# An attention block over 32 images: two probability tiles transposed by one VectorE instruction

## The chip, the cores and the metric

One core of one Trainium2 chip runs the whole program. The metric is the device time of one execution in microseconds (us), the median of three runs for the kernel before. All data are float32; matmul operands are split into a high and a low part in the fp32r format and multiplied in three passes.

## What is computed

```python
mean = jnp.mean(x, axis=(0, 2, 3), keepdims=True)          # x: (32, 128, 32, 32)
var = jnp.var(x, axis=(0, 2, 3), keepdims=True)
t = (x - mean) * jax.lax.rsqrt(var + EPS)
t = t * gamma[None, :, None, None] + beta[None, :, None, None]
t = t.reshape(B, C, H * W).transpose(0, 2, 1)
kqv = t @ W_kqv.T + b_kqv
q, k, v = jnp.split(kqv, 3, axis=-1)
s = jnp.einsum('bnc,bmc->bnm', q, k) / scale
attn = jax.nn.softmax(s, axis=-1)
o = jnp.einsum('bnm,bmc->bnc', attn, v)
o = o @ W_proj.T + b_proj
o = o.transpose(0, 2, 1).reshape(B, C, H, W)
return o + x
```

Batch statistics per channel, then for each of 32 images attention of 1024 tokens over 1024 tokens with 128 channels, a projection, and the input added.

## The kernel before

**Opening.** All 32 images are loaded once for the statistics (VectorE, L442) while TensorE multiplies the weights together; about the first 57 us. The weights, an identity matrix, two intermediate matrices and the statistics each have a tensor of their own.

**Steps.** The rest goes in steps of one tile: 128 tokens of one image against all its 1024. An image is 8 tiles, here called steps 0 to 7 of the image; the code runs pairs of images (16 steps), the first and the last pair written out, the fourteen between in a loop. Each engine has its own program in which a step's work stands in a fixed order, with semaphores between the engines. Four tiles make a group; the group, not the tile, is moved, multiplied by the values and scaled.

A tile's way: TensorE makes its scores (six matmuls, `score_tile`, L611 to L613) in one of two PSUM buffers, as soon as the exponentials two tiles earlier are done. VectorE takes the negated row maximum (`row_max`, L484). ScalarE writes the exponentials to `probs` (L347), two slots by tile parity. VectorE transposes them in blocks of 32x32 into `turned` (`turn_blocks`, L495), in the step after the tile's own and behind that step's row maximum. When the four tiles of a group are there, SyncE issues 16 DMAs (`move`, L192, four for each of four slabs) that carry the blocks across partitions to `pt_raw`. In the steps 7 to 10 after the group's first tile ScalarE casts one slab per step to `pt_high` (L340), ahead of that step's exponentials, and GpSimd subtracts to `pt_low` (L245). From step 11 on TensorE does six of the group's 24 value matmuls per step (L634) behind the step's scores; the first of them waits for all four casts of the group. VectorE then scales and adds (`scale_values` L508, `output` L516) in step 15.

Between these stand, once per image and at fixed steps: ScalarE centres the next image at steps 1 and 2, behind the exponentials (L312), casts it at 3, and takes the high part of each projection; TensorE projects values at steps 3 and 4 (L596) and keys at 5 and 6 (L589 to L591); VectorE takes low parts at steps 4 and 5 (`v_low`, L479), 6 and 2 (`y_low`, L474). Scaling falls to steps 3 and 7.

VectorE's order in a step is row maximum, scaling if any, transposition of the tile before, low part if any. The transposition of a group's first tile also waits until all moves of the group two before have landed, since `turned` has two buffers:

```python
if t == 0:
    for a in range(BLOCKS):
        after(dve, moved[a], (group - 1) * MOVE_COUNT)
dve.wait_ge(exp_ready, tile + 1)
```

Of the kernel before, what the change touches and what calls it, by code (L numbers as in the profile page):

```python
# [10 lines left out]
P = 128  # L11
BATCHES, CHANNELS, TOKENS = 32, 128, 32 * 32
BANK = 512
EPS = 1e-5
TILES = TOKENS // P
GROUP = BANK // P
# [3 lines left out]
PAIR = 2 * TILES  # L20
PAIRS = BATCHES // 2
PAIR_GROUPS = PAIR // GROUP
# [7 lines left out]
BLOCKS = P // BLOCK  # L30
# [2 lines left out]
Y_STEPS, Y_HIGH_STEPS, Y_LOW_STEPS = (5, 6), (6, 7), (6, 2)  # L33
SMALL = 8
INVERSES = 16
PROBS = 2
XSLOTS = 4
STAT_SLOTS, STAT_BATCHES = 8, 1
STAT_ROUNDS = BATCHES // (STAT_SLOTS * STAT_BATCHES)
# [1 line left out]
SIX = 6  # L41


def after(engine, semaphore, count):

    if not isinstance(count, int) or count > 0:
        engine.wait_ge(semaphore, count)
# [11 lines left out]
def attention_program(nc, x, gamma, beta, w_kqv, b_kqv, w_proj, b_proj, inverses, out):  # L59
# [6 lines left out]
    with ExitStack() as ctx:  # L66
        sb = lambda name, shape, dt=F32: ctx.enter_context(nc.sbuf_tensor(name, shape, dt))
# [1 line left out]
        sem = lambda name: ctx.enter_context(nc.semaphore(name))  # L69


        w_in = sb("w_in", [P, 3, CHANNELS])
        wp_in = sb("wp_in", [P, CHANNELS])
        col_in = sb("col_in", [P, len(columns_in)])
        gamma_c, beta_c, bp_c, bq_c, bv_c = (col_in[:, k:k + 1] for k in range(len(columns_in)))
        ident = sb("ident", [P, P])
        wp_t = sb("wp_t", [P, CHANNELS])
        a_raw = sb("a_raw", [P, CHANNELS])
        a_scaled = sb("a_scaled", [P, CHANNELS])
        a_high = sb("a_high", [P, CHANNELS], F32R)  # L80
        a_low = sb("a_low", [P, CHANNELS], F32R)
        v_weight = sb("v_weight", [P, CHANNELS])
        y_bias = sb("y_bias", [P, 1])
        out_bias = sb("out_bias", [P, 1])
        stats = sb("stats", [P, BATCHES * TOKENS // BANK * SIX])
        moments = sb("moments", [P, 2])
        bn = sb("bn", [P, 9])
        neg_mean, var_eps, root, r0, newton, r1, gain, offset, unread = (bn[:, k:k + 1] for k in range(9))
# [7 lines left out]
        y_low = sb("y_low", [P, 2, TOKENS], F32R)  # L96
        v_high = sb("v_high", [P, 2, TILES * CHANNELS], F32R)
        v_low = sb("v_low", [P, 2, TILES * CHANNELS], F32R)
        probs = sb("probs", [P, PROBS, TOKENS])
        turned = sb("turned", [P, 2, BLOCKS, TILES, GROUP, BLOCK])  # L100
        pt_raw = sb("pt_raw", [P, BLOCKS, TILES * P])
        pt_high = sb("pt_high", [P, 2, BLOCKS, TILES, P], F32R)
# [38 lines left out]
        exp_ready = sem("exp_ready")  # L141
        turned_ready = sem("turned_ready")
# [14 lines left out]
        def x_slot(pair, parity):  # L157

            return ((pair % 2) * 2 + parity) * TOKENS
# [10 lines left out]
        @block.sync  # L170
        def _(sp):
            def stat_load(rnd, k):
                first = (rnd * STAT_SLOTS + k) * STAT_BATCHES
                sp.dma_start(stat_in[:, k, :].rearrange("p (b t) -> p b t", b=STAT_BATCHES),
                             x_v[:, bass.ds(first, STAT_BATCHES), :]).then_inc(stat_in_ready[k], 16)

            def load(pair, parity):
                sp.dma_start(x_in[:, bass.ds(x_slot(pair, parity), TOKENS)],
                             x_v[:, bass.ds(2 * pair + parity, 1), :].rearrange("p b t -> p (b t)"),
                             ).then_inc(x_ready[parity], 16)  # L180

            def move(group, buf, a):

                if a == 0:

                    sp.wait_ge(turned_ready, (group + 1) * GROUP)
                    sp.sem_inc(sp_waits)

                after(sp, pt_low_ready, (group - 1) * BLOCKS + a + 1 if not isinstance(group, int) or group else 0)

                for q in (0, 2, 1, 3):
                    sp.dma_start(pt_raw[q * BLOCK:(q + 1) * BLOCK, a, :],  # L192
                                 turned[a * BLOCK:(a + 1) * BLOCK, buf, q].rearrange("p m t i -> p (m t i)"),
                                 ).then_inc(moved[a], 16)

            def moves(group, buf):
                for a in range(BLOCKS):
                    move(group, buf, a)

            for rnd in range(STAT_ROUNDS):  # L200
                for k in range(STAT_SLOTS):
                    if rnd:

                        sp.wait_ge(stat_in_used, (rnd - 1) * STAT_SLOTS + (k + 1))
                    stat_load(rnd, k)
            load(0, 0)
            load(0, 1)

            sp.wait_ge(x_ready[0], 16)
            load(1, 0)  # L210
            sp.wait_ge(x_ready[1], 16)
            load(1, 1)

            for g in range(PAIR_GROUPS):
                moves(g, g % 2)
            with sp.Fori(1, PAIRS) as pair:
                for g in range(PAIR_GROUPS):
                    moves(pair * PAIR_GROUPS + g, g % 2)

            for parity in range(2):  # L220
                sp.wait_ge(out_stored[parity], 16 * PAIRS)
# [48 lines left out]
        def _(act):  # L270
# [30 lines left out]
            for h in range(BANKS):  # L301
                s = slice(h * BANK, (h + 1) * BANK)
# [36 lines left out]
                act.wait_ge(moved[a], group * MOVE_COUNT + MOVE_COUNT)  # L339
                nc.scalar.copy(pt_high[:, buf, a].rearrange("p m i -> p (m i)"), pt_raw[:, a, :]).then_inc(pt_high_ready, 1)  # L340

            def exponentials(tile, j):
                act.wait_ge(max_ready, tile + 1)

                after(act, turned_ready, tile - 1)
                s = j % SMALL
                nc.scalar.activation(probs[:, j % PROBS, :], scores[j % 2][:, :], ACT.Exp, bias=neg_max[:, s:s + 1],  # L347
                                     scale=1.0, accum_out=row_sum[:, s:s + 1]).then_inc(exp_ready, 1)
# [54 lines left out]
            def compute(pair, j, last):  # L403
                batch, parity, r = pair * 2, j // TILES, j % TILES
                for a in range(BLOCKS):
                    event = lagged(pair, j, SLAB_LAG + a)
                    if event:
                        slab_high_part(event[0] * PAIR_GROUPS + event[1], event[1] % 2, a)
                if j >= PAIR:
                    return  # L410
                if r in V_HIGH_STEPS:
                    proj_high_part(batch + parity, BANKS + V_HIGH_STEPS.index(r), parity)
                if not (last and parity):
                    if r == HIGH_STEP:
                        u_high_part(batch + (parity + 1), 1 - parity)
                    if r in Y_HIGH_STEPS:
                        proj_high_part(batch + (parity + 1), Y_HIGH_STEPS.index(r), 1 - parity)
                exponentials(pair * PAIR + j, j)
                if r in CENTRE_STEPS and not (last and parity):
                    centre(*((pair, 1) if parity == 0 else (pair + 1, 0)), CENTRE_STEPS.index(r))  # L420

# [12 lines left out]
        def _(dve):  # L434
# [52 lines left out]
            def turn_blocks(tile, group, j):  # L487

                buf, t = j // GROUP % 2, j % GROUP
                if t == 0:  # L490

                    for a in range(BLOCKS):
                        after(dve, moved[a], (group - 1) * MOVE_COUNT)
                dve.wait_ge(exp_ready, tile + 1)
                nc.vector.transpose(turned[:, buf, :, :, t, :].rearrange("p q m i -> p m q i"),  # L495
                                    probs[:, j % PROBS, :].rearrange("p (m q j) -> p m q j", m=TILES, q=BLOCKS),
                                    ).then_inc(turned_ready, 1)
                if t == GROUP - 1:
                    first = j - t
                    nc.vector.reciprocal(inv_sum[:, first % INVERSES:first % INVERSES + GROUP],  # L500
                                         row_sum[:, first % SMALL:first % SMALL + GROUP]).then_inc(inv_ready, 1)
# [17 lines left out]
            def step(pair, j, first=False, last=False):  # L519
                batch, parity, r = pair * 2, j // TILES, j % TILES  # L520
                if j < PAIR:
                    row_max(pair * PAIR + j, j)
                event = lagged(pair, j, OUT_LAG)
                if event:
                    scale_values(event[0] * PAIR_GROUPS + event[1], event[1])
                    output(event[0] * PAIR_GROUPS + event[1], event[0], event[1] // GROUPS, event[1] % GROUPS)

                if j > 0:
                    if j <= PAIR:
                        turn_blocks(pair * PAIR + (j - 1), pair * PAIR_GROUPS + (j - 1) // GROUP, j - 1)  # L530
                elif not first:
                    turn_blocks((pair - 1) * PAIR + (PAIR - 1), (pair - 1) * PAIR_GROUPS + (PAIR_GROUPS - 1), PAIR - 1)
                if j < PAIR:
                    if r in V_LOW_STEPS:
                        proj_low_part(batch + parity, BANKS + V_LOW_STEPS.index(r), parity)
                    if r == Y_LOW_STEPS[1] and not (first and j == r):
                        proj_low_part(batch + parity, 1, parity)
                    if not (last and parity):
                        if r == Y_LOW_STEPS[0]:
                            proj_low_part(batch + (parity + 1), 0, 1 - parity)  # L540


            for h in range(BANKS):
                s = slice(h * BANK, (h + 1) * BANK)
# [138 lines left out]
```

## Time and profile before

| what | value |
|---|---|
| median of three runs | 895.87 us (895.09 to 899.44) |
| profiled execution | 895.03 us, span of its instructions 893.2 us |
| mean granted TensorE clock | 0.993 |
| TensorE matmul busy | 820.2 us, 92% |
| VectorE busy | 803.2 us, 90% |
| ScalarE busy | 702.0 us, 79% |
| GpSimd busy | 689.4 us, 77% |

The busy times are of one profiled execution, of which 1.8 us lie outside the span. A matmul's end is modelled in the profile, and neighbours overlap, so the starts are what is read: in an unbroken run a 512-column matmul starts every 0.23 us. On VectorE and ScalarE too an instruction starts a little before the one ahead of it has ended, so the price of an instruction in a full queue is the distance from its start to the next start.

### The profile page before, as it was taken

How to read it: one execution, taken by the hardware profiler on the slowest of the kernel's cores; microseconds unless marked ns; L12 is line 12 of the kernel's file. 1: busy time of each engine (PE TensorE's matmuls, PEld its weight loads, DVE VectorE, ACT ScalarE, POOL GpSimd, SP SyncE). 2: the span in 40 equal slices, each digit the busy share in tenths (PEclk: the TensorE clock that was granted, in tenths of full speed). 3: DMA queues.
4: the chain of work that ended last, by engine and by line, in shares of the span. 5: the costliest groups of instructions: out<-in, count | busy, mean ns of one | idle time of the engine just before them, and what ended most of it. 6: DMA issues, size and time to landing. Idle time of an engine off the chain costs nothing.

```text
span 893.2 us, 14702 instructions
## 1 busy us (share of the span) xinstructions
PE 820.2 (92%) x3789; PEld 673.4 (75%) x3789; DVE 803.2 (90%) x908; ACT 702.0 (79%) x1005; POOL 689.4 (77%) x325
## 2 busy tenths in 40 slices
PE   1048999999999999999999999999999999999984
PEld 1035888888888888888887878888888888887863
DVE  6979999999999999999989899999999999998961
ACT  1048888988888888988888888888888898887861
POOL 0005989888888888888888888888888889887884
PEclk9999999999999999999999999999999999999998
DMA  9936789888889899988888988889988888898783
GB/s 337 410 111 159 190 227 246 231 221 231 232 223 234 217 233 240 227 226 226 236 226 221 225 224 228 226 221 218 239 226 227 232 233 220 233 233 225 197 224 111
DMA packets 82683, 201.94 MB, mean 226 GB/s; under 512 B 28912, under 2 KB 29424, under 8 KB 82672
## 3 DMA queue, kind: packets, MB, share of 16 engines
q1 hardware_dynamic: 54336, 153.16, 65.8%
q10 hardware_dynamic: 28336, 48.64, 19.4%
q8 instruction: 6, 0.10, 0.0%
q14 instruction: 5, 0.04, 0.0%
HBM read 50.60 MB, written 16.91 MB: 76 GB/s over the span
## 4 chain that ended last, share of the span: by engine, by line
PE 59%; DVE 12%; issue 8%; POOL 7%; SPq 6%; DMA 6%; ACT 1%; DVEq 0%; POOLq 0%; ACTq 0%
PE value_sums L634 26%; PE scores L611 9%; PE scores L612 8%; PE scores L613 8%; POOL pt_low L245 6%; SPq L192 6%; DMA pt_raw<-turned 5%; PE projected L596 4%; DVE neg_max L484 4%; DVE turned L495 3%; DVE stats L442 2%; PE projected L589 1%; PE projected L590 1%; PE projected L591 1%; DMA turned<-in_x 1%
## 5 line engine op out<-in xcount | busy, mean ns | idle before, releaser
L245 POOL TENSOR_TENSOR pt_low<-pt_raw,pt_high 128x1024 fp32r<-128x1024 f32 x256 | 613.8, 2410 | 126.2 <-ACT pt_high L340 125.7
L347 ACT ACTIVATE probs<-scores,neg_max 128x1024 f32<-128x1024 f32 x256 | 286.1, 1118 | 88.3 <-DVE neg_max L484 85.3
L495 DVE STREAM_TRANSPOSE turned<-probs 128x1024 f32<-128x1024 f32 x256 | 315.0, 1231 | 27.5 <-DMA pt_raw<-turned 27.4
L484 DVE TENSOR_REDUCE neg_max<-scores 128x1 f32<-128x1024 f32 x256 | 307.4, 1201 | 15.7 <-PE scores L613 15.1
L340 ACT CAST pt_high<-pt_raw 128x1024 fp32r<-128x1024 f32 x256 | 267.2, 1044 | 41.9 <-DMA pt_raw<-turned 40.1
L611 PE MATMUL scores<-u_high,y_high 128*128 128x512 f32 x512 | 207.2, 405 | 5.3 <-ACT probs L347 4.1
L612 PE MATMUL scores<-u_low,y_high 128*128 128x512 f32 x512 | 200.8, 392 | 0.0
L613 PE MATMUL scores<-u_high,y_low 128*128 128x512 f32 x512 | 200.0, 391 | 0.0
L634 PE MATMUL value_sums<-pt_high,v_high 128*128 128x512 f32 x512 | 141.1, 399 | 10.5 <-ACT pt_high L340 10.3
L634 PE MATMUL value_sums<-pt_high,v_low 128*128 128x512 f32 x512 | 137.7, 392 | 0.0
L634 PE MATMUL value_sums<-pt_low,v_high 128*128 128x512 f32 x512 | 136.6, 390 | 0.0
L634 PEld LDWEIGHTS value_sums<-pt_high,v_high 128*128 128x128 f32 x512 | 96.1, 191 | 37.1 <-ACT pt_high L340 11.1
L235 POOL TENSOR_TENSOR u_low<-u,u_high 128x512 fp32r<-128x512 f32 x62 | 80.2, 1294 | 51.2 <-ACT u_high L318 51.2
L611 PEld LDWEIGHTS scores<-u_high,y_high 128*128 128x128 f32 x512 | 96.6, 189 | 30.3 <-ACT probs L347 10.0
L634 PEld LDWEIGHTS value_sums<-pt_high,v_low 128*128 128x128 f32 x512 | 97.3, 190 | 20.6
L613 PEld LDWEIGHTS scores<-u_high,y_low 128*128 128x128 f32 x512 | 96.3, 188 | 21.1
L634 PEld LDWEIGHTS value_sums<-pt_low,v_high 128*128 128x128 f32 x512 | 96.1, 188 | 20.4
L612 PEld LDWEIGHTS scores<-u_low,y_high 128*128 128x128 f32 x512 | 96.5, 189 | 17.2
L596 PEld LDWEIGHTS projected<-v_weight,u 128*128 128x128 f32 x512 | 66.9, 191 | 5.1
L596 PE MATMUL projected<-v_weight,u 128*128 128x128 f32 x512 | 67.3, 274 | 0.0
L508 DVE TENSOR_TENSOR value_sums<-value_sums,inv_rows 128x512 f32<-128x512 f32 x64 | 44.1, 689 | 20.8 <-PE value_sums L634 20.8
L589 PE MATMUL projected<-u_high,a_high 128*128 128x512 f32 x64 | 26.3, 410 | 36.3 <-DVE u_low L546 34.9
(61 smaller groups left out, 508.3 us busy)
## 6 DMA issues: line engine op xcount, KB each, us to landing
pt_raw<-turned SPq DMA_DIRECT2D x1024, 128.0 KB, 3.3
turned<-in_x SPq DMA_DIRECT2D x32, 512.0 KB, 8.8
inv_rows<-inverses ACTq DMA_DIRECT2D x64, 256.0 KB, 4.0
out_dram<-x_in ACTq DMA_DIRECT2D x32, 512.0 KB, 2.8
x_in<-in_x ACTq DMA_DIRECT2D x28, 512.0 KB, 7.2
x_in<-in_x SPq DMA_DIRECT2D x4, 512.0 KB, 7.1
inverses<-inv_sum ACTq DMA_DIRECT2D x64, 2.0 KB, 2.3
w_in<-in_w_kqv ACTq DMA_DIRECT2D x1, 192.0 KB, 4.3
```

The costliest lines, as they stand in the source:

```text
L192: sp.dma_start(pt_raw[q * BLOCK:(q + 1) * BLOCK, a, :], turned[a * BLOCK:(a + 1) * BLOCK, buf, q].rearrange("p m t i -> p (m t i)"),).then ...
L235: nc.gpsimd.tensor_tensor(u_low[:, buf, s], u[:, buf, s], u_high[:, buf, s].bitcast(F32), ALU.subtract).then_inc(u_low_ready, 1)
L245: nc.gpsimd.tensor_tensor(slab(pt_low[:, buf, a]), pt_raw[:, a, :], slab(pt_high[:, buf, a]).bitcast(F32), ALU.subtract).then_inc(pt_low_r ...
L340: nc.scalar.copy(pt_high[:, buf, a].rearrange("p m i -> p (m i)"), pt_raw[:, a, :]).then_inc(pt_high_ready, 1)
L347: nc.scalar.activation(probs[:, j % PROBS, :], scores[j % 2][:, :], ACT.Exp, bias=neg_max[:, s:s + 1], scale=1.0, accum_out=row_sum[:, s:s ...
L484: nc.vector.tensor_reduce(neg_max[:, j % SMALL:j % SMALL + 1], scores[j % 2][:, :], axis=AX.X, op=ALU.max, negate=True).then_inc(max_ready, 1)
L495: nc.vector.transpose(turned[:, buf, :, :, t, :].rearrange("p q m i -> p m q i"), probs[:, j % PROBS, :].rearrange("p (m q j) -> p m q j", ...
L596: done = nc.tensor.matmul(bank[:, t * CHANNELS:(t + 1) * CHANNELS], u[:, buf, token:token + P], v_weight[:, :], start=True, stop=True)
L611: nc.tensor.matmul(o, y_high[:, buf, rows], u_high[:, buf, s], start=True, stop=False)
L612: nc.tensor.matmul(o, y_high[:, buf, rows], u_low[:, buf, s], start=False, stop=False)
L613: done = nc.tensor.matmul(o, y_low[:, buf, rows], u_high[:, buf, s], start=False, stop=True)
L634: done = nc.tensor.matmul(value_sums[g % 2][:, :], v[:, vbuf, t * CHANNELS:(t + 1) * CHANNELS], pt[:, buf, :, t, :], start=(n == 0), stop= ...
```

## The change

`probs` grows from two slots to four, used in turn by the tile's number modulo four. The second half of it is also where the opening's weights, identity, intermediate matrices and statistics lie; they are dead when the third tile's exponentials are written there. `turn_blocks` runs in every second step and transposes the two tiles before with one instruction over 128x2048 elements; it waits for the exponentials of the second of them. The output goes to the same places in `turned` as before, so the source is one run of 2048 elements and the destination has one more stride. Counters that count transpositions count couples.

```diff
-PROBS = 2
+PROBS = 4
...
+        probs = sb("probs", [P, PROBS, TOKENS])
+        spare = probs[:, 2:PROBS, :].rearrange("p s n -> p (s n)")
+        w_in = spare[:, 0:3 * CHANNELS].rearrange("p (k c) -> p k c", k=3)
+        wp_in, ident, wp_t, a_raw, a_scaled = (spare[:, k * CHANNELS:(k + 1) * CHANNELS] for k in range(3, 8))
+        stats = spare[:, TOKENS:TOKENS + BATCHES * TOKENS // BANK * SIX]
...
-                    sp.wait_ge(turned_ready, (group + 1) * GROUP)
+                    sp.wait_ge(turned_ready, (group + 1) * (GROUP // 2))
...
-            def exponentials(tile, j):
+            def exponentials(tile, couple, j):
                 act.wait_ge(max_ready, tile + 1)
...
-                after(act, turned_ready, tile - 1)
+                after(act, turned_ready, couple - 1)
...
-                exponentials(pair * PAIR + j, j)
+                exponentials(pair * PAIR + j, pair * TILES + j // 2, j)
...
-                dve.wait_ge(exp_ready, tile + 1)
-                nc.vector.transpose(turned[:, buf, :, :, t, :].rearrange("p q m i -> p m q i"),
-                                    probs[:, j % PROBS, :].rearrange("p (m q j) -> p m q j", m=TILES, q=BLOCKS),
+                dve.wait_ge(exp_ready, tile + 2)
+                nc.vector.transpose(turned[:, buf, :, :, t:t + 2, :].rearrange("p q m t i -> p t m q i"),
+                                    probs[:, j % PROBS:j % PROBS + 2, :].rearrange("p t (m q j) -> p t m q j", m=TILES, q=BLOCKS),
                                     ).then_inc(turned_ready, 1)
-                if t == GROUP - 1:
+                if t == GROUP - 2:
...
-                    if j <= PAIR:
-                        turn_blocks(pair * PAIR + (j - 1), pair * PAIR_GROUPS + (j - 1) // GROUP, j - 1)
+                    if j <= PAIR and j % 2 == 0:
+                        turn_blocks(pair * PAIR + (j - 2), pair * PAIR_GROUPS + (j - 2) // GROUP, j - 2)
                 elif not first:
-                    turn_blocks((pair - 1) * PAIR + (PAIR - 1), (pair - 1) * PAIR_GROUPS + (PAIR_GROUPS - 1), PAIR - 1)
+                    turn_blocks((pair - 1) * PAIR + (PAIR - 2), (pair - 1) * PAIR_GROUPS + (PAIR_GROUPS - 1), PAIR - 2)
```

## Rows read from the trace of the kernel before

**Rows 1.** The page: busy time, share of the span and instructions of each engine

```profile
PE 820.2 (92%) x3789; PEld 673.4 (75%) x3789; DVE 803.2 (90%) x908; ACT 702.0 (79%) x1005; POOL 689.4 (77%) x325
```

**Rows 2.** Chain that ended last, around 314 to 339: start us, us, what

```profile
313.79 0.89 PE projected L596 x8
...
338.82 0.89 PE projected L596 x8
```

**Rows 3.** Timeline of TensorE, first value projections of two images: start us, us, instruction

```profile
87.33 1.05 PE L596 MATMUL projected<-v_weight,u 128*128 128x128 f32 x8
...
846.59 1.05 PE L596 MATMUL projected<-v_weight,u 128*128 128x128 f32 x8
```

**Rows 4.** Who waited for whom: us in total, times, longest us

```profile
DVE turned L495 <- DMA pt_raw<-turned: 27.4, 28, 2.2
```

**Rows 5.** Groups by line: busy us, mean ns, idle before

```profile
L495 DVE STREAM_TRANSPOSE turned<-probs 128x1024 f32<-128x1024 f32 x256 | 315.0, 1231 | 27.5 <-DMA pt_raw<-turned 27.4
```

**Rows 6.** Timeline of VectorE from an image's step 6 to the next one's step 1

```profile
247.18 1.23 DVE L484 TENSOR_REDUCE neg_max<-scores 128x1 f32<-128x1024 f32 x1
248.32 1.23 DVE L495 STREAM_TRANSPOSE turned<-probs 128x1024 f32<-128x1024 f32 x1
249.48 0.71 DVE L474 SCALAR_TENSOR_TENSOR y_low<-projected,y_bias,y_high 128x512 fp32r<-128x512 f32 x1
...
251.76 0.69 DVE L508 TENSOR_TENSOR value_sums<-value_sums,inv_rows 128x512 f32<-128x512 f32 x1
...
253.34 1.24 DVE L495 STREAM_TRANSPOSE turned<-probs 128x1024 f32<-128x1024 f32 x1
...
256.76 0.14 DVE L500 RECIPROCAL inv_sum<-row_sum 128x4 f32<-128x4 f32 x1
256.81 1.19 DVE L484 TENSOR_REDUCE neg_max<-scores 128x1 f32<-128x1024 f32 x1
```

**Rows 7.** Timeline of ScalarE, step 1, and the same cast in a later image

```profile
258.04 1.12 ACT L347 ACTIVATE probs<-scores,neg_max 128x1024 f32<-128x1024 f32 x1
...
259.14 0.80 ACT L312 ACTIVATE u<-x_in,bn 128x512 f32 x1
...
259.85 1.03 ACT L340 CAST pt_high<-pt_raw 128x1024 fp32r<-128x1024 f32 x1
...
513.43 1.04 ACT L340 CAST pt_high<-pt_raw 128x1024 fp32r<-128x1024 f32 x1
```

**Rows 8.** Timeline of TensorE in the same two images: step 6, then step 3's values

```profile
246.76 0.39 PE L613 MATMUL scores<-u_high,y_low 128*128 128x512 f32 x1
...
261.34 1.55 PE L634 MATMUL value_sums<-pt_high,v_high 128*128 128x512 f32 x6
...
514.72 1.65 PE L634 MATMUL value_sums<-pt_high,v_high 128*128 128x512 f32 x6 [0.19 <-ACT pt_high L340]
```

**Rows 9.** Timeline of VectorE in the first image: steps 1 to 3, 6 and 7

```profile
62.23 1.23 DVE L495 STREAM_TRANSPOSE turned<-probs 128x1024 f32<-128x1024 f32 x1
...
63.91 1.22 DVE L484 TENSOR_REDUCE neg_max<-scores 128x1 f32<-128x1024 f32 x1 [0.45 <-PE scores L613]
...
66.21 1.18 DVE L484 TENSOR_REDUCE neg_max<-scores 128x1 f32<-128x1024 f32 x1
...
76.50 0.70 DVE L474 SCALAR_TENSOR_TENSOR y_low<-projected,y_bias,y_high 128x512 fp32r<-128x512 f32 x1
77.13 1.20 DVE L484 TENSOR_REDUCE neg_max<-scores 128x1 f32<-128x1024 f32 x1
```

**Rows 10.** Timeline of TensorE there: first scores of the second image

```profile
77.35 0.47 PE L611 MATMUL scores<-u_high,y_high 128*128 128x512 f32 x1 [0.65 <-DVE y_low L474]
```

**Rows 11.** Timeline of VectorE, the last image's last transpositions

```profile
855.52 1.25 DVE L495 STREAM_TRANSPOSE turned<-probs 128x1024 f32<-128x1024 f32 x1 [1.61 <-DMA pt_raw<-turned]
...
862.04 2.36 DVE L495 STREAM_TRANSPOSE turned<-probs 128x1024 f32<-128x1024 f32 x2
```

**Rows 12.** Timeline of SyncE's DMA issues, first move of the last group

```profile
864.57 0.51 SPq L192 DMA_DIRECT2D pt_raw<-turned  x1
```

More of the change, by code:

```diff
@@ L69, in attention_program @@
         sem = lambda name: ctx.enter_context(nc.semaphore(name))
-        w_in = sb("w_in", [P, 3, CHANNELS])
-        wp_in = sb("wp_in", [P, CHANNELS])
+        probs = sb("probs", [P, PROBS, TOKENS])
[3 more added lines that the diff above has]
+        stats = spare[:, TOKENS:TOKENS + BATCHES * TOKENS // BANK * SIX]
         col_in = sb("col_in", [P, len(columns_in)])
         gamma_c, beta_c, bp_c, bq_c, bv_c = (col_in[:, k:k + 1] for k in range(len(columns_in)))
[L76 to L79, printed above, removed]
         a_high = sb("a_high", [P, CHANNELS], F32R)
@@ L84, in attention_program @@
         out_bias = sb("out_bias", [P, 1])
-        stats = sb("stats", [P, BATCHES * TOKENS // BANK * SIX])
         moments = sb("moments", [P, 2])
@@ L98, in attention_program @@
         v_low = sb("v_low", [P, 2, TILES * CHANNELS], F32R)
-        probs = sb("probs", [P, PROBS, TOKENS])
         turned = sb("turned", [P, 2, BLOCKS, TILES, GROUP, BLOCK])
```

## The prediction

> **What bounds the kernel now.** I read the busy times first. TensorE is busy 92% of the span and VectorE 90% [rows 1]; both shares include an opening in which TensorE has little to do, so the shares don't say which of the two sets the pace. The chain that ended last does: in the middle of the run it is TensorE alone, and the distance from one image's first value projection to the next one's is 313.79 to 338.82, 25.03 us [rows 2]. That is TensorE without a gap. Over the whole middle, the same instruction stands at 87.33 and 30 images later at 846.59 [rows 3]: 759.26 / 30 = 25.31 us per image. So TensorE loses 0.28 us an image, 8.4 us in all, to waits that come irregularly. Whatever the change saves on VectorE can win at most these 8.4 us in the middle; what it delays can cost without limit. Then I followed, in the timelines of the three engines, one image in which nothing waits, to find which VectorE instruction is next to delay TensorE [rows 6 to 8].
>
> **The price of the double transposition.** One takes 1231 ns [rows 5], and from its start to VectorE's next start it is 248.32 to 249.48, 1.16 us [rows 6]. No row has 128x2048. If joining saves nothing it is 2 x 1.16 = 2.32 us. At most it saves one instruction's whole fixed part, for which the nearest row is the reciprocal of four elements, 0.14 us [rows 6]: 2.18. In a full queue that reciprocal holds the engine for only 0.05 (256.76 to 256.81), which would give 2.27. I take 2.25, the middle of the two ends. A gain of 0.07 per couple is 128 x 0.07 = 9 us of VectorE time, off the path as far as VectorE is not the bound.
>
> **What is moved, and the path that it meets.** The sum of VectorE's work hardly changes, its order does. At steps 0, 2, 4, 6 stand both transpositions, at 1, 3, 5, 7 none. A row maximum can't start before its scores exist, so the time that VectorE has free in an odd step can't be used ahead, and the step behind an even one is late. I rework rows 6 from step 6. Its row maximum starts as soon as TensorE lets it: the last score matmul starts at 246.76 [rows 8], the maximum 0.42 later at 247.18, so nothing saved earlier makes it earlier.
>
> - 247.18 + 1.14 (to the next start) = 248.32, double transposition + 2.25 = 250.57, where y_low starts (before: 249.48).
> - y_low to a row maximum behind it is 76.50 to 77.13, 0.63 [rows 9]: step 7's maximum at 251.20, + 1.14 = 252.34 scaling; scaling and output up to the next start 251.76 to 253.34, 1.58: 253.92.
> - Step 0's maximum: from 253.34 to 256.76 lie two transpositions and it, so 3.42 - 2.32 = 1.10: 255.02. Double transposition: 257.27; reciprocal 0.05: step 1's maximum at 257.32. Before it was at 256.81, so it is 0.51 late.
>
> Queued behind it on ScalarE, in order, are step 1's exponentials (256.81 to 258.04, + 1.23), the centring of the next image (+ 1.10), and the fourth cast of a group (259.14 to 259.85, + 0.71) [rows 6, 7]. The cast so starts at 257.32 + 3.04 = 260.36. TensorE's first value matmul at step 3 waits for it. How soon after the cast it can start is seen where TensorE did wait for it: 513.43 to 514.72, 1.29 [rows 7, 8]. So the matmul comes at 261.65; before it stood at 261.34, with 0.20 to spare. That is 0.31 late. A matmul after a wait also runs up again: six of them take 1.65 against 1.55 [rows 8], 0.10 more. Since step 6's row maximum follows TensorE, the delay comes again every image: 25.03 + 0.41 = 25.44.
>
> How that stands to the 25.31 of before: the irregular waits are largely of the same place (the wait for the cast in rows 8 is one of them), and a step 1 that is later by 0.51 anyway hides a cast or a landing that is late by less. I count them as absorbed: 30 x (25.44 - 25.31) = +3.9 us. Ends: at 2.18 the loop is shorter by 2 x 0.07, 25.30, +0; at 2.32 it is 25.58, +8.1.
>
> The Trainium skill has the rule for this (Perfetto Trace Analysis, Optimizing Scalar/DVE Operations): larger operations pay if the engine is saturated, and if it isn't but causes bubbles on another, breaking instructions up lets work finish sooner. Here VectorE is the second kind of engine, by rows 1 and 2, so the rule speaks against the change. The skill's Vector Engine (DVE) Microarchitecture Reference, Measured stream behaviour on trn2, puts the fixed part at about 75 ns per instruction after overlap; by that the couple would be an estimated 2.32 - 0.075 = 2.245, and the sum the same to 0.3 us.
>
> **The first image.** There TensorE waits for VectorE and ScalarE, since no value matmuls fill its time. Tile 0's transposition ran at 62.23, in a gap that VectorE otherwise spends waiting for scores (the maximum at 63.91 waits 0.45 even so) [rows 9]. Now both come behind that maximum: 63.91 + 1.14 + 2.25 = 67.30 for the next one, which stood at 66.21, 1.09 late. At step 6 y_low, 76.50, comes behind a double instead of a single, another 1.09; the second image's first scores, 77.35, wait for it [rows 9, 10]. The couple at the second image's step 0 adds the same once more. One such passage, 1.1, is the lower end, three, 3.3, the upper; waits in between take up part of it, and I take 2.5.
>
> **The end.** Transposition 252 waits 1.61 us for its DMA, and the last row maxima queue behind it. The last two transpositions run 862.04 to 864.40, and the last group's first move is issued at 864.57, right behind [rows 11, 12]. Now the wait comes one step later, behind one more maximum: up to 1.6 won, and 1.1 lost as the double goes before the last maximum. I take -0.5 (0 to -1.6).
>
> **At nothing.** Four slots: the exponentials never waited for theirs, as the transposition that frees a slot precedes the maximum that they also wait for. The wait for the second tile's exponentials: these start 1.23 after that tile's maximum and take 1.10 (258.04 to 259.14) [rows 7], 2.33; ahead of the couple's transposition lie that maximum and the next, 2.2 to 2.3, and at most steps scaling or a low part too, so at most some tenths are waited at step 2, where VectorE has just waited for TensorE. The group is complete at the same even step as before, so the 16 moves are issued within half a us of their old time; casts wait for them on ScalarE, and TensorE only for the fourth. The opening's tensors are moved, not worked on differently.
>
> **Sum.** 895.0 (profiled) + 3.9 + 2.5 - 0.5 = 900.9, which is + 5.9. The profiled execution lies 0.84 under the median; on the median 895.9 + 5.9 = 901.8, rounded to 902.
>
> **Rivals.**
> - *VectorE was the brake, and the change wins.* The transposition of a group's first tile waited 27.4 us in 28 places for moves to land [rows 4]; it now comes a step later, when they have landed, and 9 us of fixed parts go. If that is what caused TensorE's irregular waits, all 8.4 go: 895.9 - 8.4 + 2.5 - 0.5 = 889.5. It decides if step 1's row maximum comes less than 0.2 late, the spare time of rows 7 and 8. For it: VectorE at 90% and those 27.4 us. The Trainium skill's grouping rule (Perfetto Trace Analysis, Optimizing Scalar/DVE Operations) would have it so if VectorE counted as saturated. Against: the maximum at 247.18 waits for TensorE, and from there the reckoning leaves no choice. 13%.
> - *The middle stays as it is*: the 0.31 falls into time that the irregular waits took already, and nothing else moves: 895.9 + 2.5 - 0.5 = 897.9. For: the mean of before already holds 0.28. 25%.
> - *Joining saves nothing, or irregular waits stay beside the regular one.* At 2.32 it is +8.1 in the middle, 895.9 + 8.1 + 2.0 = 906.0; with half of the irregular waits on top (4) 910. 17%.
> - *Forecast*, 898.5 to 906: 45%.
>
> **How the numbers follow.** About 0.5%, 4.5 us, is what a measurement of this kernel can tell from no change: the bounds are 891.4 and 900.4. Faster: the first rival, 13%. Same: the second, and the quarter of the forecast's share below 900.4: 36%. Slower: 51%. The range leaves out the first rival and what lies beyond the third: 894 to 910.
>
> **What would show it.** After: 128 transpositions of 128x2048 at 2.25 to 2.35 us each; the time in VectorE's queue up to the next start near 2.25. TensorE's period per image regular at about 25.4 instead of 25.03 to 26; its longest wait in the middle is that of the step-3 value matmul for the cast L340, in nearly every image. Transpositions waiting for DMA well under 27 us. First scores of the second image near 79.4 instead of 77.35. Wrong if the period stays at 25.03, if that wait isn't regular, or if step 1's row maximum isn't late against TensorE.

## The result, and the profile after

The changed kernel takes 901.37 us (median of 22 runs, 900.15 to 903.75), the kernel before 897.12 us (22 runs, 890.51 to 902.54). The ratio is 1.0059, with a 95% interval of 1.0044 to 1.0073: slower, by 5.3 us as the ratio has it and by 4.25 as the two medians have it. Beside the 902 forecast the size fits; the more telling thing is that the runs of before spread over 12 us and those of after over 3.6. The profiled execution of after has a span of 899.4 us, 6.2 more than that of before: 0.2 up to the first image's first value projection, 2.7 from there to the second image's, 3.4 over the 30 images of the middle, and 0.1 less behind them.

The busy times of the changed kernel: VectorE has 128 instructions fewer and 6 us less work than in [rows 1], and the kernel is slower.

```profile
PE 821.4 (91%) x3789; PEld 672.3 (75%) x3789; DVE 796.9 (89%) x780; ACT 697.6 (78%) x1005; POOL 689.8 (77%) x325
```

TensorE's timeline of after, the rows that answer to [rows 3]: 852.91 - 90.25 = 762.66 us for 30 images, 25.42 us each against 25.31. That is + 3.4 us in the middle. The second image's first value projection comes 2.92 us later than at 87.33; the first scores of all, at 57.37 before and 57.72 after, account for 0.35 of it.

```profile
90.25 0.94 PE L593 MATMUL projected<-v_weight,u 128*128 128x128 f32 x7
...
852.91 1.05 PE L593 MATMUL projected<-v_weight,u 128*128 128x128 f32 x8
```

The groups by line, the row that answers to [rows 5]: two tiles take 2301 ns instead of 2 x 1231, and the wait for landings is all but gone.

```profile
L492 DVE STREAM_TRANSPOSE turned<-probs 128x2048 f32<-128x2048 f32 x128 | 294.6, 2301 | 1.0 <-ACT probs L344 0.5 <-DMA pt_raw<-turned 0.3
```

VectorE's timeline of after, from step 6 of an image to step 1 of the next, answers to [rows 6]. Step 6's maximum waits for scores (1.26 us idle). The double transposition holds the queue 253.25 to 255.48, 2.23 us; y_low comes behind it; step 0's second one, 259.94 to 262.17, stands ahead of step 1's maximum. From step 6's maximum to step 1's it is 262.23 - 252.11 = 10.12 us. In [rows 6] it was 9.63.

```profile
252.11 1.23 DVE L481 TENSOR_REDUCE neg_max<-scores 128x1 f32<-128x1024 f32 x1 [1.26 <-PE scores L610]
253.25 2.30 DVE L492 STREAM_TRANSPOSE turned<-probs 128x2048 f32<-128x2048 f32 x1
255.48 0.71 DVE L471 SCALAR_TENSOR_TENSOR y_low<-projected,y_bias,y_high 128x512 fp32r<-128x512 f32 x1
256.11 1.21 DVE L481 TENSOR_REDUCE neg_max<-scores 128x1 f32<-128x1024 f32 x1
...
259.94 2.30 DVE L492 STREAM_TRANSPOSE turned<-probs 128x2048 f32<-128x2048 f32 x1
262.17 0.14 DVE L497 RECIPROCAL inv_sum<-row_sum 128x4 f32<-128x4 f32 x1
262.23 1.19 DVE L481 TENSOR_REDUCE neg_max<-scores 128x1 f32<-128x1024 f32 x1
```

ScalarE's timeline of after, step 1 of that image (as [rows 7]): exponentials, centring, fourth cast, one directly behind the other.

```profile
263.45 1.12 ACT L344 ACTIVATE probs<-scores,neg_max 128x1024 f32<-128x1024 f32 x1 [0.97 <-DVE neg_max L481]
...
264.55 0.81 ACT L309 ACTIVATE u<-x_in,bn 128x512 f32 x1
...
265.26 1.04 ACT L337 CAST pt_high<-pt_raw 128x1024 fp32r<-128x1024 f32 x1
```

TensorE's timeline of after at the same place (as [rows 8]): the last score matmul starts at 266.00, the next would start 0.23 later, and the value matmul starts at 266.55, 1.29 after the cast. It waits 0.32 us, and it and the five behind it then take 1.65. Of the 30 images of the middle 29 have this wait, 0.23 or 0.31 long in most of them by turns.

```profile
266.00 0.39 PE L610 MATMUL scores<-u_high,y_low 128*128 128x512 f32 x1
266.55 1.65 PE L631 MATMUL value_sums<-pt_high,v_high 128*128 128x512 f32 x6 [0.15 <-issue]
```

The waits of after name it only in part. Weight loading stands ahead of the matmul, and its idle time is put down to "issue", 28 times 0.5 us: in the image shown the cast ended at 265.26 + 1.04 = 266.30, and the weight load began only at 266.54, when the profile shows nothing left to wait for. A reader who looked only for the cast's name would miss it.

```profile
DVE neg_max L481 <- PE scores L610: 53.4, 66, 1.6
...
PEld value_sums L631 <- issue: 14.5, 28, 0.6
```

The first image (as [rows 9, 10]), VectorE and then TensorE: no transposition until 65.24, the maximum behind it at 67.47 instead of 66.21, y_low at 78.70 instead of 76.50, and the second image's first scores 2.17 us idle for it, at 79.55 instead of 77.35.

```profile
65.24 2.30 DVE L492 STREAM_TRANSPOSE turned<-probs 128x2048 f32<-128x2048 f32 x1
67.47 2.32 DVE L481 TENSOR_REDUCE neg_max<-scores 128x1 f32<-128x1024 f32 x2
...
78.70 0.71 DVE L471 SCALAR_TENSOR_TENSOR y_low<-projected,y_bias,y_high 128x512 fp32r<-128x512 f32 x1
```

```profile
79.55 0.47 PE L608 MATMUL scores<-u_high,y_high 128*128 128x512 f32 x1 [2.17 <-DVE y_low L471]
```

### The profile page after: what moved, and what is told of

Its sections match the earlier page's. It is cut to its first block, busy times and chain, and to the rows that moved or that the text cites. A ratio compares the mean times of both kernels' runs of the same rounds, so it can differ in the third digit from the quotient of the medians.

```text
span 899.4 us, 14572 instructions
## 1 busy us (share of the span) xinstructions
PE 821.4 (91%) x3789; PEld 672.3 (75%) x3789; DVE 796.9 (89%) x780; ACT 697.6 (78%) x1005; POOL 689.8 (77%) x325
## 4 chain that ended last, share of the span: by engine, by line
PE 83%; DVE 6%; issue 3%; DMA 3%; SPq 3%; ACT 1%; POOL 0%; ACTq 0%; DVEq 0%
PE value_sums L631 36%; PE scores L608 12%; PE scores L609 12%; PE scores L610 12%; PE projected L593 6%; SPq L189 2%; DVE probs L439 2%; DMA pt_raw<-turned 2%; DVE turned L492 2%; PE projected L586 2%; PE projected L587 2%; PE projected L588 2%; DVE neg_max L481 1%; DMA turned<-in_x 1%; ACT probs L344 0%
## 5 line engine op out<-in xcount | busy, mean ns | idle before, releaser
L492 DVE STREAM_TRANSPOSE turned<-probs 128x2048 f32<-128x2048 f32 x128 | 294.6, 2301 | 1.0 <-ACT probs L344 0.5
L631 PEld LDWEIGHTS value_sums<-pt_high,v_high 128*128 128x128 f32 x512 | 94.7, 190 | 45.1 <-issue 14.5
```

The source lines that it names most:

```text
L492: nc.vector.transpose(turned[:, buf, :, :, t:t + 2, :].rearrange("p q m t i -> p t m q i"), probs[:, j % PROBS:j % PROBS + 2, :].rearrange ...
L631: done = nc.tensor.matmul(value_sums[g % 2][:, :], v[:, vbuf, t * CHANNELS:(t + 1) * CHANNELS], pt[:, buf, :, t, :], start=(n == 0), stop= ...
```

## The experiments

The theory, called the order theory in the expectations: the sum of VectorE's work is not what costs; the couples at steps 6 and 0 make step 1's row maximum late against TensorE, and behind it stand exponentials, centring, fourth cast and the step-3 value matmul. The rivals: the long instruction or the late groups cost wherever they stand (the price theory); or the layout costs; or the change only makes late landings worse. Every ratio is to the kernel before, run on the same chip beside it. Its median there, in the second column, differs by up to 6.6 us from chip to chip, so times in us can be compared only between kernels run beside the same one, and ratios of different chips only roughly. "Period" is the distance of the second and the last image's first value projections, over 30, in the profiled execution.

| kernel | before beside it, us | ratio to before (95%) | period, us |
|---|---|---|---|
| before | - | 1 | 25.31 |
| after | 897.12 | 1.0059 (1.0044 to 1.0073) | 25.42 |
| couples for tiles 0 to 3 alone | 899.56 | 0.9980 (0.9962 to 0.9997) | 25.33 |
| couples for tiles 4 to 7 alone | 899.56 | 1.0025 (1.0008 to 1.0042) | 25.44 |
| four slots, single | 896.02 | 0.9992 (0.9972 to 1.0012) | 25.39 |
| after, first image single | 896.02 | 1.0023 (1.0003 to 1.0043) | 25.47 |
| before, small load | 892.96 | 0.9941 (0.9918 to 0.9963) | 25.07 |
| after, small load | 892.96 | 1.0086 (1.0062 to 1.0110) | 25.40 |
| after, centring ahead at step 1 | 899.56 | 1.0132 (1.0104 to 1.0160) | 25.73 |
| the same with small load | 896.02 | 1.0018 (0.9997 to 1.0040) | 25.26 |
| before, centring ahead at step 1 | 899.56 | 0.9967 (0.9943 to 0.9992) | 25.38 |
| after, centring at steps 0 and 2 | 896.02 | 1.0045 (1.0025 to 1.0066) | 25.48 |
| after, three repairs | 892.96 | 1.0040 (1.0022 to 1.0057) | 25.31 |
| before, load in halves | 892.96 | 0.9968 (0.9950 to 0.9986) | 25.09 |

**Which couples cost.** Two kernels join one half of the tiles each.

```diff
+JOINED = (0, 2)          # the other kernel: (4, 6)
...
+                for start, n in ((j - 2, 2), (j - 1, 1)):
+                    if (start < 0 and first) or start + n > PAIR:
+                        continue
+                    of, k = (pair, start) if start >= 0 else (pair - 1, start + PAIR)
+                    if is_joined(of, k) != (n == 2) or (n == 2 and k % 2):
+                        continue
+                    turn_blocks(of * PAIR + k, of * PAIR_GROUPS + k // GROUP, k, n)
```

Tiles 0 to 3: 

> The changed kernel, but only tiles 0 to 3 of each image in couples (steps 2 and 4); tiles 4 to 7 singly at steps 5 to 7 and 0, as before. Order theory: nothing between step 6 and step 1 is changed against before, so no regular wait; period 25.0 to 25.3, and the first image costs 1 us: 892 to 899. Price theory: half of the couples, half of the loss: 899.

Tiles 4 to 7: 

> The changed kernel, but only tiles 4 to 7 of each image in couples (steps 6 and the next image's 0); tiles 0 to 3 singly. Order theory: the whole regular wait of the step-3 value matmul stays, period 25.4, and the first image costs 1 to 2 us: 900 to 901. Price theory: half of the loss, 899, and a period between 25.2 and 25.3.

The first has a median of 896.85 us and irregular periods from 25.01 to 25.95, as before; its step-3 value matmul is late in 16 of the 30 images, as irregularly as in before, where it is 13. The second has 901.57, and periods of 25.37 to 25.49 in 24 of the 30 images. The waits of the second kernel show the same 28 waits as the fully changed one:

```profile
PEld value_sums L667 <- issue: 14.5, 28, 0.6
```

So the period's regular part is made by the couples at steps 6 and 0 alone. It is the pattern that shows it, not the mean of one trace: the kernel with four slots and single transpositions, below, has a mean of 25.39 from periods of 25.01 to 26.90. The price theory gave both kernels half of the loss and the second a period of 25.2 to 25.3; the first kernel loses nothing (it is even 0.2% faster than before, with 0.03 to 0.38 as the interval), and the second has the whole regular period, so it falls. In time the second shows only 0.25% (0.08 to 0.42), about half of the fully changed kernel's 0.59; the kernel before took 2.4 us longer beside it than beside after, so the pair settles where the regular wait comes from and not its price. What no run tells apart is the joining and the place: two single transpositions standing together at steps 6 and 0 were not tried.

**The layout.** Four slots, the opening's tensors in two of them, single transpositions. 

> Four slots of probabilities and the opening's tensors in two of them, as in the changed kernel, but every tile transposed singly in the step after its own, as before. Order theory: the memory costs nothing, so no difference from before that can be measured (within 0.3%), irregular waits of 25.0 to 25.9 us per image as before. Rival, that the place of the tensors or the wider reuse costs: 0.3% or more slower than before.

```diff
+JOINED = ()
```

896.16 us, no difference from before: the memory costs nothing that can be measured.

**The first image.** 

> The changed kernel, with the first image's eight tiles transposed singly as before, all others in couples. Order theory: the 2.4 us lost in the first image come back but for what the second image's first couples cost there, 0.5 to 1: second image's first value projection 1.5 to 2.4 us earlier against the first scores, period in the middle 25.42 as in the changed kernel, 899 to 900. Rival, that the first image's loss is made good later anyway: same as the changed kernel, 901.4.

```diff
+FIRST_SINGLE = True
...
+    if FIRST_SINGLE and isinstance(pair, int) and pair == 0 and j < TILES:
+        return False
```

898.23 us. From the first to the second image's first value projection it is 22.25 us, as in the kernel before (22.23) and 2.7 less than in the changed one (24.95). The loss there is real and comes back whole, more than the 1.5 to 2.4 expected. The period stays regular, 25.37 to 25.49 in 23 images; its mean is 25.47 instead of 25.42.

**Where the irregular waits of before come from.** The load of a later image, issued by ScalarE at step 6, is cut to 32 of its 1024 tokens.

```diff
-                act.dma_start(x_in[:, bass.ds(x_slot(pair, parity), TOKENS)],
-                              x_v[:, bass.ds(2 * pair + (4 + parity), 1), :].rearrange("p b t -> p (b t)"),
+                act.dma_start(x_in[:, bass.ds(x_slot(pair, parity), BLOCK)],
+                              x_v[:, bass.ds(2 * pair + (4 + parity), 1), 0:BLOCK].rearrange("p b t -> p (b t)"),
```

In the kernel before: 

> The kernel before, with the load of a later image at step 6 cut to 32 of its 1024 tokens (output not the reference's from the fifth image on). If the irregular waits of before come from slabs that land late beside that load, they go: period 25.03 to 25.08 in nearly every image, 889 to 892. If they come from VectorE's order, they stay, near 25.3.

In the changed kernel: 

> The changed kernel with the same small load (same part left out). Order theory: the regular wait of the step-3 value matmul has nothing to do with landings, so the period stays at 25.38 to 25.45 and the time at 899 to 901, now 1.0 to 1.3% above the kernel before with the small load. Landing theory (the change costs because it makes the late landings worse): the wait goes, period 25.05, 890 to 893.

This pair decides. In both kernels 992 of the 1024 tokens of each image from the fifth on are not loaded. Before with the small load takes 887.91 us (887.17 to 888.50), its period is 25.01 to 25.07 in 28 of the 30 images, and the waits of the casts for landings fall from 46 to 8; those of the transpositions, [rows 4], fall from 28 to 4. The waits of the casts in the kernel before:

```profile
ACT pt_high L340 <- DMA pt_raw<-turned: 40.1, 46, 4.1
```

And with the small load:

```profile
ACT pt_high L340 <- DMA pt_raw<-turned: 12.2, 8, 3.1
...
DVE turned L495 <- DMA pt_raw<-turned: 3.9, 4, 1.5
```

The landings themselves show it. In the kernel before, the moves of the third and the fourth slab of a group of tiles 0 to 3 land 5.7 and 4.9 us after they are issued (medians of the middle), and 3.2 and 2.7 with the small load; those of the other group take 3.0 and 2.6 either way.

The changed kernel with the small load hardly moves: 900.49 us, 25.40. Its casts wait for landings almost as little, and the regular wait stands as it was:

```profile
PEld value_sums L631 <- issue: 14.3, 28, 0.6
...
ACT pt_high L337 <- DMA pt_raw<-turned: 16.3, 13, 3.3
```

So with hardly any late landings the change costs 900.49 - 887.91 = 12.6 us. The two profiled executions differ by 10.3, as the one of before is the slowest of its six and the other the fastest: 30 x (25.40 - 25.07) = 9.9 in the middle, 2.7 in the first image, and 2.3 less ahead of that and behind the last image. Against the kernel before with its whole load the change shows only 5.3, because that kernel loses time to late landings, 892.96 - 887.91 = 5.1 us by the medians and 30 x (25.31 - 25.07) = 7.2 by the traces, which the regular wait of the changed one covers: there the third and the fourth slab land 5.4 and 4.6 us after their issue, hardly sooner, and the period is 25.42 with the whole load and 25.40 with the small one. The changed kernel with the whole load was not run beside this pair.

**Taking the centring out of the queue.** If the centring stands between the late exponentials and the cast, it can be put elsewhere.

```diff
+                if r == CENTRE_STEPS[0] and not (last and parity):
+                    centre(*((pair, 1) if parity == 0 else (pair + 1, 0)), 0)
                 exponentials(pair * PAIR + j, pair * TILES + j // 2, j)
-                if r in CENTRE_STEPS and not (last and parity):
-                    centre(*((pair, 1) if parity == 0 else (pair + 1, 0)), CENTRE_STEPS.index(r))
+                if r == CENTRE_STEPS[1] and not (last and parity):
+                    centre(*((pair, 1) if parity == 0 else (pair + 1, 0)), 1)
```

In the changed kernel: 

> The changed kernel with one edit: at step 1 of an image ScalarE centres the next image's first half ahead of its exponentials instead of behind them. Order theory (double transpositions make step 1's row maximum 0.5 us late, and behind it stand exponentials, centring, fourth cast, and TensorE's step-3 value matmul): the centring leaves that queue, the cast comes 0.7 us earlier, and the regular wait of 0.3 to 0.4 us per image goes. Period per image 25.03 to 25.15 instead of 25.42, the whole 889 to 894 us, below the kernel before. Price theory (VectorE held for 2.2 us at a time, or groups handed to the moves late, costs wherever it stands): period stays at 25.4, time at 901.

In the kernel before: 

> The kernel before with the same edit of the centring. Order theory: in it step 1's exponentials follow the third cast with no time between, so the centring in front of them makes them 0.6 to 0.7 us later and uses up the 0.4 us that the scores two steps on have to spare; the fourth cast gains 0 to 0.1. Period 25.03 to 25.4, time 891 to 900, no clear gain over before. If the centring is simply the better order whatever stands on VectorE, this kernel gains as much as the changed one does with it.

The first expectation failed: 911.19 us, the slowest of all. Half of it came out, the step-3 value matmul no longer waits (it starts 1.65 after the cast instead of 1.29). But a new wait stands one place earlier. ScalarE's timeline of this kernel, steps 0 and 1: the third cast waits 1.10 us for its slab to land, the centring follows it, and only then the exponentials, at 598.37.

```profile
594.39 1.12 ACT L344 ACTIVATE probs<-scores,neg_max 128x1024 f32<-128x1024 f32 x1
...
596.70 1.05 ACT L337 CAST pt_high<-pt_raw 128x1024 fp32r<-128x1024 f32 x1 [1.10 <-DMA pt_raw<-turned]
597.65 0.81 ACT L309 ACTIVATE u<-x_in,bn 128x512 f32 x1
...
598.37 1.09 ACT L344 ACTIVATE probs<-scores,neg_max 128x1024 f32<-128x1024 f32 x1
```

TensorE's scores of step 3 need the PSUM buffer that these exponentials empty, and wait:

```profile
599.61 0.50 PE L610 MATMUL scores<-u_high,y_high 128*128 128x512 f32 x1 [0.27 <-ACT probs L344]
```

In 24 of the 30 images they do. The waits of this kernel, in all:

```profile
ACT pt_high L337 <- DMA pt_raw<-turned: 80.3, 80, 3.6
...
PEld scores L610 <- ACT probs L344: 30.6, 37, 2.0
```

The centring was taken out of the queue behind VectorE and put into the queue behind a landing. The order theory had followed only one of two chains that end close together. In the kernel before, the same edit gains 0.33% (0.08 to 0.57), where no clear gain was expected. Its trace has the wait that the order theory forecast: no value matmul of step 3 is late, and the scores of step 3 are in 13 images, 7.0 us in all. Why the median is lower all the same is open; the profiled execution, 898.41 us, is above it, and the kernel before was not profiled beside it.

**The same with the small load.** 

> The kernel with the centring ahead of step 1's exponentials, and the load of a later image at step 6 cut to 32 of its 1024 tokens (the rest of the slot keeps what lay there, so from the fifth image on the output is not the reference's). If the late landings of the even groups' slabs come from that load of 512 KB running beside their moves, the casts wait for DMA under 30 us instead of 80 and the time falls to 890 to 896. If they come from the moves and their issue alone, the casts wait 60 to 80 us and the time stays above 903.

897.99 us, by the ratios 1.1% less than without. That is just above the 890 to 896 expected, and the casts wait 50.2 us for landings, not under 30: it lies between the two forecasts. No cast of steps 0 and 1 waits for its landing any more and no scores of step 3 wait; that part of the reading holds. What waits now is the first cast of the other group, at step 3, 1.2 us in 29 of the 30 images, and the key projections behind it in 16:

```profile
ACT pt_high L337 <- DMA pt_raw<-turned: 50.2, 39, 3.8
```

That group's moves start behind the couple at step 0, which the change makes later against TensorE: a third place where it costs, hidden as long as the step-3 wait comes first (in the changed kernel itself this cast waits once). Not all of it is the couple's. In the kernel before with the centring ahead, whose load is whole, the same cast waits too, 0.6 us in 19 images, but only one key projection is late.

**Centring at steps 0 and 2.** 

> The changed kernel with the next image's halves centred at steps 0 and 2 instead of 1 and 2, behind the exponentials of those steps. In the trace with the centring ahead of step 1's exponentials the step-3 value matmul no longer waits, but step 3's scores do (24 images, 12.5 us): they wait for step 1's exponentials, these for the centring, that for the third cast, and that for its slab to land. At step 0 the centring stands ahead of the wait for the landing, so if that reading is right it costs nothing there: step-3 scores wait under 3 us in all, the value matmul not at all, period 25.05 to 25.25, 890 to 896. If the landing itself is late because TensorE runs without its regular wait, whatever ScalarE does, the waits for scores stay near 12 us and the time near 908.

```diff
-CENTRE_STEPS, HIGH_STEP, LOW_STEP = (1, 2), 3, 3
+CENTRE_STEPS, HIGH_STEP, LOW_STEP = (0, 2), 3, 3
```

900.58 us and a period of 25.48, missed by 5 us. The scores of step 3 wait 1.1 us in all and the value matmul not at all, as expected. But scores of step 2 wait 3.8 us in six images, behind the second cast's landing, and the key projections 2.2 in eleven; the casts wait 73.3 us for landings. One wait was traded for others.

**A real kernel with fewer late landings.** The whole load, in two halves one step apart, each with semaphores of its own.

```diff
-STORE_LAG, RELOAD_LAG = OUT_LAG + 1, OUT_LAG + 3
+STORE_LAG, RELOAD_LAGS = OUT_LAG + 1, (OUT_LAG + 3, OUT_LAG + 4)
...
+                for h in range(BANKS):
+                    event = lagged(pair, j, RELOAD_LAGS[h])
+                    if event and event[1] % GROUPS == GROUPS - 1 and not last:
+                        reload(event[0], event[1] // GROUPS, h)
```

On the kernel before: 

> The kernel before with the whole load of a later image, but in two halves of 256 KB, at steps 6 and 7. If a burst of 512 KB is what makes the slabs land late, half of the lateness goes: period 25.05 to 25.2, 890 to 894, faster than before by 0.3 to 0.7%. If the volume counts, same as before.

890.26 us against 892.96 for before beside it, faster by 0.32% (0.14 to 0.50), period 25.09. It doesn't contain the change. With the centring ahead of step 1 on the kernel before (0.33%, on another chip) it is the largest gain here of a kernel that leaves nothing out. Its waits:

```profile
DVE turned L497 <- DMA pt_raw<-turned: 13.2, 20, 1.5
ACT pt_high L341 <- DMA pt_raw<-turned: 11.8, 8, 3.9
```

On the changed kernel, with the first image single and the centring at steps 0 and 2: 

> The changed kernel with the first image's tiles transposed singly, the centring at steps 0 and 2, and the load in halves at steps 6 and 7. The three repairs together, if each works by its reading: no first-image loss, no regular wait, fewer late landings: period 25.1 to 25.3, 889 to 896. If late landings stay: 898, as the first two repairs alone would give.

896.15 us and a period of 25.31, both just above what was expected, and still 0.4% above before. The three repairs do their part (first image 21.98 us, the value matmul waits once, no scores of steps 2 and 3 wait), and what is left is again behind the couples: at step 4 the double transposition waits for the exponentials of the second tile, whose cast waited at step 3, and the value projection's low part stands behind it. VectorE's timeline of this kernel:

```profile
521.75 2.31 DVE L524 STREAM_TRANSPOSE turned<-probs 128x2048 f32<-128x2048 f32 x1 [0.41 <-ACT probs L374]
523.98 0.14 DVE L533 RECIPROCAL inv_sum<-row_sum 128x4 f32<-128x4 f32 x1
524.04 0.66 DVE L507 TENSOR_TENSOR v_low<-projected,v_high 128x512 fp32r<-128x512 f32 x1
```

The key projections are late in 19 images, starting 0.14 us behind the end of that low part in nearly all of them.

## Why the prediction came out as it did, step by step

- *TensorE sets the pace, 25.03 us an image at best.* Held: with the small load the kernel before runs at 25.01 to 25.07.
- *The double transposition, 2.25 us (2.18 to 2.32).* It holds the queue 2.23 us. The 0.09 that a couple saves is real and brings the changed kernel nothing.
- *Step 1's maximum 0.51 late, the value matmul 0.31, 0.10 for running up, period 25.44.* The maximum comes 10.12 - 9.63 = 0.49 later. The matmul is 0.32 late in the image shown and 0.23 or 0.31 in most, and six matmuls then take the 1.65 reckoned with. The period is 25.42. The couples of tiles 4 to 7 alone make it and those of tiles 0 to 3 don't.
- *The irregular waits of before are absorbed, + 3.9 in the middle.* It was + 3.4. The size held, the ground for it only half. The prediction put these waits largely at the same cast and left open why they come. In the trace of before the step-3 value matmul has 4.4 of the 8.4 us: 3.0 late in 13 images, 1.5 for running up again. They come from slabs that land late beside the 512 KB load; the wait at the cast is one of their ends. The Trainium skill (DMA: Bandwidth & Descriptors, Issuing engines are not separate DMA queues) has it that transfers started by the scalar, sync or gpsimd engine end up on the same 16 DMA engines and interleave there. The trace agrees: beside ScalarE's load SyncE's moves of the third slab land 5.7 us after their issue and without most of it 3.2, and the casts wait 8 times instead of 46.
- *The first image, 2.5 us (1.1 to 3.3).* It was 2.7 between the two first value projections.
- *The end, -0.5.* This step missed, and not where the prediction looked. From the last image's first value projection to the end of the last transposition it is 870.24 - 852.91 = 17.33 against 864.40 - 846.59 = 17.81, the 0.5 as reckoned, and the last group's fourth cast and first value matmul keep it: 33.0 us behind that projection against 33.7. But the group's 24 value matmuls then take 8.40 us instead of 7.84, at a mean granted clock of 0.66 instead of 0.71: TensorE had stood idle for 7.25 us before them (6.24 in before) and then ran 5.7 us of them, against 4.5, at the lower of its two levels, 1.2 GHz. So to the end of the span it is 46.5 against 46.6. The prediction took what lies behind the last transposition as unchanged. These are single traces: with the small load the same stretch is 45.1 against 46.7.
- *The sum, 902.* That it fits to 0.6 us is in part luck. Its base, 895.9, was the median of three runs, 1.2 below that of all 22, and its change of 5.9 is above the 4.25 to 5.3 measured. The measured change is also no fixed price: it depends on how many late landings the kernel before has to lose, and is 12.6 us where there are few.
- *The rival that VectorE was the brake* fell by the pair with the small load. Its 27.4 us of transpositions waiting were a sign of late landings, not their cause; the change takes these waits to 0.3 us and wins nothing.
- *The rival that the middle stays as it is* gives 25.31. The 25.42 of after is too near to settle it, but the regular wait in 29 of 30 images does, and without late landings it is 25.40 against 25.07.

What the prediction didn't name are the places behind the first: the chain from the landings to the scores of steps 2 and 3, and the other group's casts, 1.2 us late at step 3 once the value matmul's wait is gone. It had called the later moves covered because TensorE needs only the fourth cast; the key projections need what ScalarE does behind the first.

## What to carry to other kernels

Where an engine has spare time but its instructions feed others in a fixed order, a joined instruction is paid by what stands directly behind it; rework the queue from the last point at which that engine waits for the bound one, and see who comes late. Two kernels that differ can hide each other's losses: take the irregular part away from both (here by one smaller transfer) before comparing, and the true price appears. A queue that is repaired at one place shows the next wait, so follow every chain that ends within some tenths of the first.

## What the runs showed of the hardware

- A transposition of 128x2048 float32 elements takes 2.30 us, and 2.23 us from its start to the next start in VectorE's queue; one of 128x1024 takes 1.23 and 1.16.
- A load of 512 KB issued beside the moves of 128 KB each delays their landing: 5.7 us from issue to landing for those of the third slab, 3.2 with a load of 16 KB in its place. It also makes the kernel's time uncertain: on one chip 888.5 to 895.7 us over 23 runs with it, 887.2 to 888.5 over 6 with 16 KB, 887.5 to 892.8 over 12 with two halves.
